# Norms and context rounding on GpSimd, one eviction of q, and another order of the first loads

### What does this kernel compute?

```python
x = x + xattn(ctx, ctx, layernorm(x), Wk, Wv, bv, Wq, bq, Wo, bo)   # softmax(q k^T / sqrt(128)) v
x = x + ffn(layernorm(x), router_w, router_b, w1, w3, w2)

def ffn(x):                                     # E=4 experts, F=512, K=2
    probs = softmax(x @ router_w + router_b)
    top_p, top_i = top_k(probs, 2); top_p = top_p / sum(top_p)
    gates = scatter(top_p, top_i)
    h = silu(einsum('td,edf->etf', x, w1)) * einsum('td,edf->etf', x, w3)
    return einsum('te,etd->td', gates, einsum('etf,efd->etd', h, w2))
```

### What does the change do?

- The three loads wq, wk, bq leave SyncE's queue and are issued first thing from ScalarE's. The first context load (512 KB) becomes two of 256 KB, and the first group of transposes waits only for the first of them.
- q is evicted once, as `q_hi`; `q_f` is gone. The scale 1/sqrt(128) goes into `qk_w`. VectorE makes `q_lo` from the PSUM bank, which therefore now is freed by VectorE too; the scores' first matmuls wait only for `q_hi`, those with `q_lo` wait for VectorE.
- GpSimd applies the first norm for batches 2 and 3 and the second norm for batches 0 and 1 (VectorE keeps the statistics and the other norms), and rounds the context to `ctx_hi` for all four batches. The order on GpSimd is changed with it.

```diff
+    LN1_POOL = (2, 3)
+    LN2_POOL = (0, 1)
-    READERS = {... "q": "A", ...}
+    READERS = {... "q": "AD", ...}
 # SyncE
             def load_ctx(b):
                 keys = ctx[b, 0:FULL * P, :].rearrange("(p c) d -> p c d", c=FULL)
-                sp.dma_start(ctx_sb[:, b, 0:8, :], keys[:, 0:8, :]).then_inc(ctx_loaded[b][0], 16)
+                if b == 0:
+                    sp.dma_start(ctx_sb[:, b, 0:4, :], keys[:, 0:4, :]).then_inc(ctx_start, 16)
+                    sp.dma_start(ctx_sb[:, b, 4:8, :], keys[:, 4:8, :]).then_inc(ctx_loaded[b][0], 16)
+                else:
+                    sp.dma_start(ctx_sb[:, b, 0:8, :], keys[:, 0:8, :]).then_inc(ctx_loaded[b][0], 16)
...
             sp.dma_start(xs[:, 0], xv[:, 0]).then_inc(x0_loaded, 16)
-            sp.dma_start(wq_sb[:, :], wq).then_inc(wqk_loaded, 16)
-            sp.dma_start(wk_sb[:, :], wk).then_inc(wqk_loaded, 16)
-            sp.dma_start(bq_sb[:, :], bq.rearrange("(p o) -> p o", o=1)).then_inc(wqk_loaded, 16)
             load_ctx(0)
 # GpSimd
+            def normalise(ln, dst, tiles, rstd_sem, count, out_sem):
+                pool.wait_ge(rstd_sem, count)
+                for j in range(NJ):
+                    nc.gpsimd.tensor_scalar(dst[:, j, :], tiles[:, j, :], mean_var[:, ln, j, 0:1],
+                                            rstd[:, ln, j:j + 1], ALU.subtract, ALU.mult).then_inc(out_sem, 1)
+            def ln1(b):
+                rstd_of(0, var1_ready, rstd1_ready, b + 1)
+                pool.wait_ge(filled, place[("xn1T", b - 1)] + 1)
+                normalise(0, xn1, x_sb[:, NJ * b:NJ * (b + 1), :], rstd1_ready, b + 1, xn1_ready)
+            def ln2(b):
+                rstd_of(1, var2_ready, rstd2_ready, b + 1)
+                if b >= 1:
+                    pool.wait_ge(filled, place[("xn2T", b - 1)] + 1)
+                normalise(1, xn2, x2[:, NJ * b:NJ * (b + 1), :], rstd2_ready, b + 1, xn2_ready)
+            def context_high(b):
+                if b == 0:
+                    pool.wait_ge(ctx_start, 16)
+                pool.wait_ge(ctx_loaded[b][0], 16)
+                if b >= 1:
+                    pool.wait_ge(pv_done, b)
+                nc.gpsimd.tensor_copy(ctx_hi[:, :, :], ctx_sb[:, b, 0:SPLIT_C, :]).then_inc(ctx_high, 1)
...
+            context_high(0)
+            context_low(0)
             rstd_of(0, var1_ready, rstd1_ready, 2)
-            rstd_of(0, var1_ready, rstd1_ready, 3)
-            context_low(0)
+            ln1(2)
             bias_x()
             for b in range(1, B):
                 if b >= 2:
-                    rstd_of(1, var2_ready, rstd2_ready, b - 1)
-                if b + 2 < B:
-                    rstd_of(0, var1_ready, rstd1_ready, b + 3)
+                    ln2(b - 2)
                 for k in pieces_beside(b):
                     weight_low(k)
+                if b + 2 < B:
+                    ln1(b + 2)
+                context_high(b)
                 context_low(b)
 # ScalarE
             def take_q(b):
                 s = ("q", b)
                 take(s)
-                if b >= 1:
-                    act.wait_ge(q_split, b)
-                nc.scalar.activation(q_f[:, :], bank(s)[:, 0:S], ACT.Identity, bias=q_bias[:, 0:1], scale=SCALE)
-                nc.scalar.activation(q_hi[:, b % 2, :], bank(s)[:, 0:S], ACT.Identity, bias=q_bias[:, 0:1],
-                                     scale=SCALE).then_inc(act_took, 1)
+                nc.scalar.activation(q_hi[:, b % 2, :], bank(s)[:, 0:S], ACT.Identity,
+                                     bias=q_bias[:, 0:1]).then_inc(act_took, 1)
...
+            act.dma_start(bq_sb[:, :], bq.rearrange("(p o) -> p o", o=1)).then_inc(wqk_loaded, 16)
+            act.dma_start(wq_sb[:, :], wq).then_inc(wqk_loaded, 16)
+            act.dma_start(wk_sb[:, :], wk).then_inc(wqk_loaded, 16)
             nc.scalar.preload_act_table(ACT.Exp)
...
-            nc.scalar.activation(qk_w[:, :], qk[:, 0:D], ACT.Copy).then_inc(act_took, 1)
+            nc.scalar.activation(qk_w[:, :], qk[:, 0:D], ACT.Copy, scale=SCALE).then_inc(act_took, 1)
 # VectorE
             def q_low(b):
-                dve.wait_ge(act_took, takes(("q", b), "A"))
-                nc.vector.tensor_tensor(q_lo[:, b % 2, :], q_f[:, :], q_hi[:, b % 2, :].bitcast(F32),
-                                        ALU.subtract).then_inc(q_split, 1)
+                s = ("q", b)
+                dve.wait_ge(act_took, takes(s, "A"))
+                nc.vector.scalar_tensor_tensor(q_lo[:, b % 2, :], bank(s)[:, 0:S], q_bias[:, 0:1],
+                                               q_hi[:, b % 2, :].bitcast(F32), ALU.add,
+                                               ALU.subtract).then_inc(dve_took, 1)
...
-            context_high(0)
...
-                    ln1(b + 1)
...
-                if b == B - 1:
-                    ln2(b - 2)
                 maxima(2 * b + 1)
...
-                elif b >= 2:
-                    ln2(b - 2)
...
-                context_high(b)
 # TensorE
             def fill_ctxT(b, g):
...
-                if g in (0, 2):
+                if b == 0 and g == 0:
+                    pe.wait_ge(ctx_start, 16)
+                elif g in (0, 2) or b == 0 and g == 1:
                     pe.wait_ge(ctx_loaded[b][g // 2], (16, 32)[g // 2])
...
             def score(t, h):
-                if j == 0:
-                    pe.wait_ge(q_split, b + 1)
+                if j == 0 and h == 0:
+                    pe.wait_ge(act_took, takes(("q", b), "A"))
...
+                if j == 0 and h == 0:
+                    pe.wait_ge(dve_took, takes(("q", b), "D"))
                 for c0, c1 in pieces:
                     ins = nc.tensor.matmul(score_columns(c0, c1), low, ctxT_hi[:, b % 2, c0:c1], start=False, stop=True)
```

More of the change, by code:

```diff
@@ L88, in xattn_moe_program @@
         xn1T = sb("xn1T", [P, S])
-        q_f = sb("q_f", [P, S])
         q_hi = sb("q_hi", [P, 2, S], F32R)
@@ L166, in xattn_moe_program @@
         wqk_loaded, wvo_loaded, small_loaded = sem("wqk_loaded"), sem("wvo_loaded"), sem("small_loaded")
+        ctx_start = sem("ctx_start")
         ctx_loaded = [(sem(f"ctx_first{b}"), sem(f"ctx_rest{b}")) for b in range(B)]
@@ L182, in xattn_moe_program @@
         pc_copied = sem("pc_copied")
-        q_split = sem("q_split")
         var1_ready, rstd1_ready, xn1_ready = sem("var1_ready"), sem("rstd1_ready"), sem("xn1_ready")
@@ L194, in xattn_moe_program @@
         dve_step = sem("dve_step")
-        READERS = {"qk_w": "A", "woT": "A", "vo_w": "A", "out_bias": "A", "xn1T": "A", "q": "A", "ctxT": "AD",
+        READERS = {"qk_w": "A", "woT": "A", "vo_w": "A", "out_bias": "A", "xn1T": "A", "q": "AD", "ctxT": "AD",
                    "probsT": "A", "probsT_split": "AD", "attn": "D", "xn2T": "AD", "logits": "D", "gates": "A",
@@ L621, in ln1_stats @@
                 dve.wait_ge(x0_loaded if b == 0 else x_loaded, 16)
+                if b - 1 in LN1_POOL:
+                    dve.wait_ge(xn1_ready, NJ * b)
                 norm_stats(0, x_sb[:, NJ * b:NJ * (b + 1), :], var1_ready)
@@ L662, in probs_low @@
                                         probsT_hi[at].bitcast(F32), ALU.subtract).then_inc(dve_took, 1)
[L664 to L668, removed]
-            def q_low(b):
-                dve.wait_ge(act_took, takes(("q", b), "A"))
-                nc.vector.tensor_tensor(q_lo[:, b % 2, :], q_f[:, :], q_hi[:, b % 2, :].bitcast(F32),
-                                        ALU.subtract).then_inc(q_split, 1)
+            def q_low(b):
+                s = ("q", b)
[3 more added lines that the diff above has]
+                                               ALU.subtract).then_inc(dve_took, 1)
             def weight_low_late(k):
@@ L694, in residual @@
                 dve.wait_ge(dve_took, takes(s, "D"))
+                if b - 1 in LN2_POOL:
+                    dve.wait_ge(xn2_ready, NJ * b)
                 norm_stats(1, x2[:, NJ * b:NJ * (b + 1), :], var2_ready)
```

### Where does the old version spend its time?

One profiled execution on the slowest core, in us unless ns is written; L12 is line 12 of the kernel. 1 busy time (PEld: TensorE's weight loads), 2 busy tenths in 40 slices (PEclk: granted clock), 3 DMA queues, 4 the chain that ended last, 5 costly groups with the idle time before them and its releaser, 6 DMA issues.

```text
span 153.0 us, 2388 instructions
## 1 busy us (share of the span) xinstructions
PE 141.1 (92%) x789; PEld 118.5 (77%) x789; DVE 104.7 (68%) x237; ACT 90.8 (59%) x187; POOL 69.3 (45%) x60
## 2 busy tenths in 40 slices
PE   7695989999999999999979999989999999999981
PEld 7564767999999889888968887856868888788861
DVE  2178979579998994953968655977663946263773
ACT  3256686989488936688324777463565365665540
POOL 2301077006914261632693555339276566556700
PEclk9999999999999999999999999999999999999997
DMA  3987910000501300130000281000006002000002
GB/s 77 293 268 272 371 57 4 0 2 2 137 4 22 115 4 0 38 99 4 0 0 0 58 310 52 0 0 0 0 4 274 2 0 73 0 0 0 0 0 69
DMA packets 7365, 10.00 MB, mean 65 GB/s; under 512 B 1173, under 2 KB 5050, under 8 KB 7098
## 3 DMA queue, kind: packets, MB, share of 16 engines
q1 hardware_dynamic: 7354, 9.86, 19.8%
HBM read 9.31 MB, written 0.54 MB: 64 GB/s over the span
## 4 chain that ended last, share of the span: by engine, by line
PE 67%; DVE 14%; issue 6%; ACT 5%; DMA 3%; POOL 2%; SPq 1%; DVEq 0%; POOLq 0%; ACTq 0%
PE scores L928 8%; PE scores L930 8%; PE scores L929 8%; PE transit L962 5%; PE acc L928 5%; PE acc L930 5%; PE acc L929 5%; PE acc L1007 4%; PE scores L982 4%; PE scores L985 3%; PE scores L983 3%; DVE row_max L632 3%; DMA ctx_sb<-in_ctx_dram 3%; DVE xn L617 2%; DVE probsT_lo L661 2%
## 5 line engine op out<-in xcount | busy, mean ns | idle before, releaser
L401 POOL TENSOR_TENSOR probsT_lo<-probs,probsT_hi 128x512 fp32r<-128x512 f32 x19 | 24.2, 1272 | 19.8 <-ACT probsT_hi L560 19.8
L928 PE MATMUL scores<-xn2T_hi,w_hi 128*128 128x512 f32 x64 | 26.2, 409 | 0.0
L929 PE MATMUL scores<-xn2T_lo,w_hi 128*128 128x512 f32 x64 | 25.3, 395 | 0.0
L930 PE MATMUL scores<-xn2T_hi,w_lo 128*128 128x512 f32 x64 | 25.3, 395 | 0.0
L846 DVE TENSOR_TENSOR probs<-scores,probs 128x512 f32<-128x512 f32 x20 | 13.8, 690 | 16.1 <-ACT probs L554 10.3
L560 ACT ACTIVATE probsT_hi<-probs 128x512 fp32r<-128x512 f32 x20 | 12.7, 634 | 19.6 <-DVE probs L846 19.6
L346 POOL TENSOR_TENSOR rstd<-var_eps,neg_half 128x2 f32<-128x2 f32 x8 | 6.1, 761 | 34.8 <-DVE var_eps L612 34.7
L554 ACT ACTIVATE probs<-scores 128x512 f32<-128x512 f32 x31 | 18.1, 587 | 1.4 <-PE scores L930 1.4
L401 POOL TENSOR_TENSOR probsT_lo<-ctx_sb,probsT_hi 128x512 fp32r<-128x512 f32 x9 | 11.7, 1296 | 11.6 <-ACT probsT_hi L560 11.6
L632 DVE TENSOR_REDUCE row_max<-scores 128x1 f32<-128x1024 f32 (+1 forms) x16 | 15.4, 984 | 2.0 <-PE scores L985 1.7
L461 ACT ACTIVATE probs<-scores,neg_max 128x1024 f32<-128x1024 f32 (+1 forms) x16 | 14.8, 932 | 2.4 <-DVE neg_max L636 2.4
(11 more groups left out here) (167 smaller groups left out, 336.8 us busy)
## 6 DMA issues: line engine op xcount, KB each, us to landing
w_raw<-in_L_ffn_w_dram SPq DMA_DIRECT2D x12, 256.0 KB, 3.6
ctx_sb<-in_ctx_dram SPq DMA_DIRECT2D x4, 512.0 KB, 6.4
ctx_sb<-gates_scratch SPq DMA_DIRECT2D x2, 1024.0 KB, 4.9
ctx_sb<-in_ctx_dram SPq DMA_DIRECT2D x4, 256.0 KB
out_dram<-x_sb SPq DMA_DIRECT2D x4, 128.0 KB, 1.9
x_sb<-in_x_dram SPq DMA_DIRECT2D x1, 384.0 KB, 4.6
ctx_sb<-in_ctx_dram SPq DMA_DIRECT2D x4, 32.5 KB
x_sb<-in_x_dram SPq DMA_DIRECT2D x1, 128.0 KB, 2.1
```

The costliest lines, as they stand in the source:

```text
L401: nc.gpsimd.tensor_tensor(h_lo[:, n % 3, :], h_f[n % 3], h_hi[:, n % 3, :].bitcast(F32), ALU.subtract).then_inc(hl_done, 1)
L928: nc.tensor.matmul(dst, lhs_hi, rhs_hi, start=first, stop=False)
L929: nc.tensor.matmul(dst, lhs_hi, rhs_lo, start=False, stop=False)
L930: return nc.tensor.matmul(dst, lhs_lo, rhs_hi, start=False, stop=last)
```

### How long did it take before?

| | before |
|---|---|
| time, median of 3 runs | 154.71 us |
| the profiled execution's own time | 154.83 us |
| its span in the profile | 153.0 us |
| TensorE matmuls busy | 141.1 us (92%) |
| VectorE busy | 104.7 us (68%) |
| ScalarE busy | 90.8 us (59%) |
| GpSimd busy | 69.3 us (45%) |
| the chain that ended last, by engine | PE 67%, DVE 14%, issue 6%, ACT 5%, DMA 3%, POOL 2% |

### What did the forecast say?

In the first 12 us TensorE was taken to wait for data and the small engines, from 20 us on to be nearly saturated. 154.7 - 1.0 (start) - 0.4 (lighter VectorE) = 153.3 us, likely between 152.3 and 154.6.

### Did it help?

New time over old: 0.9939, so faster.

| | before | after |
|---|---|---|
| time, median of 20 runs each | 154.80 us | 154.42 us |
| lowest to highest | 154.52 to 156.04 us | 152.85 to 155.07 us |
| the profiled execution's own time | 154.83 us | 154.55 us |
| its span | 153.0 us | 152.8 us |
| VectorE busy / GpSimd busy | 104.7 / 69.3 us | 99.3 / 78.7 us |

The ratio of after to before is 0.9939, 95% interval 0.9916 to 0.9962: the changed kernel is faster by some 0.6%. The medians differ by 0.25% only, since the times of after lie in two groups, 6 at 152.85 to 153.40 us and 14 at 154.23 to 155.07. Before has them too, with other shares: 15 at 154.52 to 154.93 and 5 at 155.66 to 156.04. The profiled execution of after is of its upper group, that of before of its lower one.

What follows compares the result with a forecast made beforehand.

Steps and rivals of the forecast that it cites:

- The start is 1.0 us shorter.: Before the first row maximum: earlier context, no q_f eviction and no wait for q_lo save 1.0 us in all.
- 0.4 us from a lighter VectorE.: Between 20 and 30 us and 60 and 66 us: less VectorE work gives back about 0.4 us of TensorE's idle time.
- GpSimd costs nothing.: Roundings and four norms on GpSimd: results wanted some 2 us or more after they would be ready, so nothing charged.
- The way to slower that I named: At the start: first x tile, sharing DMA engines, lands 1.8 us later, kernel ends near 155.1 us; slower 0.08.

### Why the time fell within the forecast, and by less than the change had to give

The time was forecast at 153.3 us (152.3 to 154.6) and came out at 154.42, against 154.80 for the kernel before (ratio 0.9939). The direction was right. The sum was not: of its two terms, 1.0 us at the start and 0.4 behind it, the first was wrong in sign in the profiled execution (1.28 us lost) and the second was too small by more than half (1.58 us won). That these two errors nearly cancel, and the time still lies in the range, is luck.

**The main cause.** The change gained little because it moved wq, wk and bq to ScalarE's queue. With these three loads alone put back on SyncE's queue the changed kernel took 152.48 us instead of 154.42, and the kernel before with this move alone took 156.09 us instead of 154.83. The rest of the change is worth 2.4 us (152.48 us, with the kernel before at 154.87 beside it). By the profiles of these two kernels 0.68 us of that lie before the first row maximum, 0.23 from there to 49 us, where every kernel with a single eviction of q has them, and 1.29 in the stretch from there to the expert stage at 68 us (2.2 us together, as much as the two profiled executions differ). Of the last, 1.0 is GpSimd's part: with the norms and roundings back on VectorE (and twelve warm-up matmuls in both) the kernel took 154.28 us instead of 153.26. How the 0.68 us divide between the single eviction of q and the earlier context is open, since without the single eviction a collision comes in that the kernel before does not have (below).

**"The start is 1.0 us shorter."** This step failed. In the profiled execution the first row maximum came at 12.46 us instead of 11.18, 1.28 later. I had taken the weights as off the path once they are on another queue, and had asked only when the context would be there. But wk was issued no later than before (1.64 us in both) and took 3.7 us to land instead of 2.2, 4.7 with the move alone; its product started only at 5.43 to 6.37 us, against 4.34. x itself came 0.25 to 0.4 us later (its statistics start at 3.10 to 3.24 us, against 2.85). What they now share the DMA engines with is the context, issued from 1.16 us on instead of 2.58: in the third and the fourth microsecond the mean busy share of the DMA engines was 0.82 and 1.01, against 0.60 and 0.74. The Trainium skill (DMA: Bandwidth & Descriptors, "Issuing engines are not separate DMA queues") says that loads from the scalar and sync engines run on the same 16 engines and interleave, and that a second issuing engine saves only issue time; these rows agree. That it is the context's bytes that hold wk up, and not ScalarE's queue as such, fits them but is not shown; a kernel with the weights on ScalarE's queue and the context held back was not run. With the weights on SyncE's queue the first row maximum came at 10.50 us, a gain of 0.68, which is the part of my 1.0 that existed. With the weights moved even a quick TensorE (twelve warm-up matmuls) left only 0.09 of it (11.09 us).

**TensorE's clock.** Nothing of it was in the forecast. In the profiled execution of after TensorE ran at what its durations say is its lower level (1.2 GHz) to near 10 us: four transposes took 1.06 us, against 0.60 with twelve warm-up matmuls, where the first row maximum came 1.37 us earlier although wk's product started 0.5 us later. The granted clock printed is 1.00 in both. The two groups of times lie 1.4 us apart (means 153.15 and 154.59), as those of the kernel before lie 1.1 apart (154.75 and 155.86). The upper group has 5 of 20 times before and 14 of 20 after. That the groups are the two levels, and that the move of the weights is what makes the upper one more frequent, is likely, not shown. With the move alone made to the kernel before, TensorE was idle for 1.53 us ahead of the weights' product and was at the upper level none the less. With the three loads back on SyncE's queue TensorE had nothing to wait for and all four times lay below 152.7 us, and still the four transposes took 1.02 us. They took 0.60 us when q was evicted twice besides, though TensorE's instructions had started within 0.01 us of each other up to 5.4 us. The Trainium skill (TensorE: Matmul & The Clock Gate, "What's actually happening") says that the monitor runs free of the kernel's start and the moment of the rise varies; this pair, both levels behind the same work at the same times, agrees.

**"0.4 us from a lighter VectorE."** Right in kind, off in size. The sum counted TensorE's idle time in two windows, 0.31 us between 20 and 30 us and 0.31 between 60 and 66. The second went; the first did not (0.60 us idle after). But the stretch from neg_max of tile 5 to the expert stage fell from 20.40 to 19.06 us, 1.34, with 0.24 more ahead of it. TensorE was idle in more of that stretch than the window read: 0.70 us in the 19 us from 52 to 71 before, nothing after. And the norm at 62 us took 1.40 us, beside a GpSimd subtraction; one of the same size takes 0.60 alone. It stood on VectorE ahead of the row maximum that the exponentials wait for: with the norms on GpSimd that row maximum began 1.29 us earlier (61.50 us instead of 62.79), and the stretch was 0.99 shorter (19.10 instead of 20.09 us). The stretch is 0.3 us shorter than before even without GpSimd's part. Which piece of the change gives that is not shown: with the weights' move alone it stayed at 20.40 us, and with q evicted twice again beside GpSimd's part it was 19.06.

**"GpSimd costs nothing."** Right from 20 us on: a rounding took 1.04 us there, a norm 1.58, and no wait of TensorE's for ctx_lo appears. At the start it was luck: beside its context subtraction a VectorE instruction that reads SBUF twice is held up, and q_lo escapes only because the change also made it read PSUM. With q evicted twice again (and the weights on SyncE's queue) q_lo took 1.84 us instead of 0.47, the first row maximum came 1.31 us later, and the kernel took 154.24 us instead of 152.48. The first norm did not always escape: beside GpSimd's rounding it took 1.44 us instead of 0.60 in the profile of after, of which TensorE waited for 0.15.

**The way to slower that I named**, x landing 1.8 us late, was the right mechanism on the wrong tile: x slipped by 0.4 us at most, the product that waits for wk by 1.1 to 2.0.

### What carries over to other kernels?

A load moved to a second queue was not off the first one's way here: ask which bytes the first matmul needs, and let them land before the bulk starts, even if that puts them in one queue ahead of it. When work goes to GpSimd, list the VectorE instructions beside it that have both operands in SBUF, or turn one SBUF tile into another as the norm does (1.40 us beside GpSimd, 0.60 alone); an operand left in PSUM kept q_lo free. The same list shows what a move can give: the norm at 62 us cost VectorE 1.40 us, not 0.60, as long as it stood there beside GpSimd's subtraction. And where the times of a kernel fall into two groups, find the group of the profiled execution before two traces are compared.

### What did the runs show of the hardware?

- A VectorE subtraction of 128x256 with both operands in SBUF took 1.84 us beside a GpSimd subtraction, against 0.42 alone; with one operand in PSUM 0.47 us, beside it or not. The Trainium skill (SBUF — State Buffer, "Who interferes with whom") states it as an exclusive port pair that a VectorE instruction with two SBUF inputs contends for when GpSimd reads SBUF; the rows agree, down to the end 0.27 us behind GpSimd's.
- A norm of VectorE (two instructions of 128x128, SBUF to SBUF) took 0.60 us alone, 1.40 us beside a GpSimd subtraction of 128x512 and 1.44 us beside GpSimd's rounding of 128x1024.
- A load of 64 KB issued at 1.64 us took 2.0 to 2.2 us to land ahead of the context's loads in one queue, and 3.7 to 4.7 us from a second queue beside them.
- TensorE's level can differ behind the same work at the same times: after a warm-up of 3.78 us and starts equal to 0.01 us, four transposes at 5.83 us took 1.02 us in one kernel and 0.60 in another, whose TensorE work up to there is the same. After about 3.8 us of warm-up they also took 0.60 us behind 1.53 us of idle time, and 1.06 us behind 0.61 us. The printed granted clock was 1.00 in all. What decides it is left open.
- Twelve instead of eight warm-up matmuls cost nothing that was seen: the weights landed behind them (5.95 us, warm-up done by 5.53).
